# Four elementwise operations moved from GpSimd to VectorE in a gated-recurrence, feed-forward layer on 8 cores

## The edit

Four operations are issued on VectorE (`vop`) and no longer on GpSimd (`gop`). Their place in the program, their operands and their waits stay.

```diff
@@ prefix stage, 24 times, 128x2048 float32
-                tu = gop(lambda E: E.tensor_tensor(out=r1(4, Twin), in0=r1(2, Twin),
+                tu = vop(lambda E: E.tensor_tensor(out=r1(4, Twin), in0=r1(2, Twin),
                                                    in1=r1(3, Twin), op=OP.mult),
                          reads=(tag + "k", tag + "v"), writes=(tag + "u",),
                          wait=[ek[-1], ev[-1], pxq.get("scan0")])
@@ own stage, 8 times, 128x2048 float32
-            tu = gop(lambda E: E.tensor_tensor(out=r1(4, Town), in0=r1(2, Town),
+            tu = vop(lambda E: E.tensor_tensor(out=r1(4, Town), in0=r1(2, Town),
                                                in1=r1(3, Town), op=OP.mult),
                      reads=(tag + "k", tag + "v"), writes=(tag + "u",),
                      wait=[ek[-1], ev[-1], prv.get("scan0")])
@@ own stage, 8 times, 128x2048 to bf16
-            tyl = gop(lambda E, o=ylo(c, Town), h=yhi(c, Town): E.tensor_tensor(
+            tyl = vop(lambda E, o=ylo(c, Town), h=yhi(c, Town): E.tensor_tensor(
                 out=o, in0=r1(0, Town), in1=h, op=OP.subtract),
                 reads=(tag + "q", f"yl{c}"), writes=(f"yl{c}",), wait=[tyh, y4])
@@ feed-forward part of the mixer, 128 times, 128x512 to bf16
-                tf_last = gop(lambda E, o=tflo(hc, gw), i=bc1(gw), h=tfhi(hc, gw):
+                tf_last = vop(lambda E, o=tflo(hc, gw), i=bc1(gw), h=tfhi(hc, gw):
                               E.tensor_tensor(out=o, in0=i, in1=h, op=OP.subtract),
                               reads=("tfl",), writes=("tfl",), wait=[th2])
                 tf_prev = tf_last
```

## The computation

```python
# mixer (h1 = rms-normalised input)
proj = x @ in_proj_w.T
q, k, v, a, g = jnp.split(proj, 5, axis=-1)
q = _rms(q, EPS_FP32)
k = jnp.tanh(k)
a = jnp.clip(jax.nn.sigmoid(a + 2.0), 0.6, 0.9995)
u = k * v
...
def step(state, inp):            # over chunks of 64 positions
    ac, uc = inp
    prefix = jnp.cumprod(ac, axis=1)
    acc = jnp.cumsum(uc / jnp.maximum(prefix, 1e-06), axis=1)
    states = prefix * (state[:, None] + acc)
    return (states[:, -1], states)
...
y = gate * (q * memory) + (1.0 - gate) * v
return y.reshape(B, S, D) @ out_proj_w.T
...
x = x + RES_SCALE * _mixer(h1, in_proj_w, out_proj_w)
h2 = norm2_w * _rms(x, 1e-06)
mlp = jax.nn.silu(h2 @ fc_w.T) @ proj_w.T
return x + RES_SCALE * mlp
```

## The kernel as it stood

| what | value |
|---|---|
| profiled execution, its own time | 8478.87 us |
| span of the slowest core in it | 8477.4 us |
| TensorE matmul busy | 5138.5 us (61%) |
| VectorE busy | 3048.5 us (36%) |
| ScalarE busy | 1169.5 us (14%) |
| GpSimd busy | 399.5 us (5%) |
| line 625, GpSimd, product of the prefix stage, 24 times | 4498 ns each |
| line 845, GpSimd, product of the own stage, 8 times | 4515 ns each |
| line 903, GpSimd, low half of y, 8 times | 4054 ns each |
| line 1054, GpSimd, low half in the feed-forward part, 128 times | 1153 ns each |
| TensorE's waits for line 1054, 4 times | 12.5 us together |
| prefix stage (84 to 3500 us), granted clock | 0.76 |
| own stage (3660 to 4960 us), granted clock | 0.84 |
| mixer's feed-forward part (5211 to 6640 us), granted clock | 0.97 |

### Profiler output for the unedited kernel

The page is one execution under the profiler, slowest core; times in us unless marked ns, Lnnn a source line. Parts: engine busy times, 40 slices in busy tenths (PEclk is TensorE's granted clock), DMA queues, the critical chain, the costliest instruction groups (busy, mean ns, idle before and its releaser), DMA issues.

```text
span 8477.4 us, 61354 instructions; the slowest of 8 cores (8442.9 to 8477.4 us)
## 1 busy us (share of the span) xinstructions
PE 5138.5 (61%) x20995; PEld 2135.9 (25%) x20995; DVE 3048.5 (36%) x4851; ACT 1169.5 (14%) x1521; POOL 399.5 (5%) x220
## 2 busy tenths in 40 slices
PE   3676635766256783257887868998999204442146
PEld 0232202323012330022332333443444101111012
DVE  3444444443434444525354331000000125653343
ACT  2111111111121111211111102010101002230000
POOL 0000000000000000000000000010101000000100
PEclk7788757888578886578887888999999656775567
DMA  1011110111101101030000011322323332221222
GB/s 48 23 48 49 56 45 23 45 45 48 60 14 52 47 20 40 3 74 18 18 15 18 15 60 43 99 92 90 100 90 100 102 111 87 82 82 57 82 71 85
DMA packets 173351, 478.24 MB, mean 56 GB/s; under 512 B 20148, under 2 KB 20472, under 8 KB 160760
## 3 DMA queue, kind: packets, MB, share of 16 engines
q1 hardware_dynamic: 173048, 474.31, 17.6%
HBM read 386.11 MB, written 88.09 MB: 56 GB/s over the span
## 4 chain that ended last, share of the span: by engine, by line
PE 51%; DVE 20%; DMA 13%; ACT 6%; issue 4%; DVEq 4%; SPq 1%; POOL 1%; ACTq 0%; POOLq 0%
PE ps L489 27%; PE ps L1042 8%; PE ps L1075 8%; DVEq L65 3%; DMA AR<-w1T 3%; PE ps L1366 3%; DVE AR L446 3%; DMA AR<-w2T 3%; DMA AR<-sp_h 2%; DVE AR L510 2%; ACT AR L442 2%; PE ps L330 2%; DMA AR<-wipT 1%; PE ps L326 1%; DVE AR L814 1%
## 5 line engine op out<-in xcount | busy, mean ns | idle before, releaser
L489 PE MATMUL ps<-AR 128*128 128x512 bf16 x10752 | 2476.7, 395 | 727.3 <-DVE AR L446 709.6
L489 PEld LDWEIGHTS ps<-AR 128*128 128x128 bf16 x10752 | 1082.9, 101 | 2132.2 <-issue 961.8
L446 DVE TENSOR_TENSOR AR<-AR 128x1024 bf16<-128x1024 f32 x184 | 335.3, 1822 | 2031.6 <-ACT AR L442 2031.6
L1042 PE MATMUL ps<-AR 128*128 128x512 bf16 x3072 | 673.0, 383 | 78.0 <-DVE AR L1024 78.0
L1075 PE MATMUL ps<-AR 128*128 128x512 bf16 x3072 | 670.4, 382 | 12.5 <-POOL AR L1054 12.5
L1366 PE MATMUL ps<-AR 128*128 128x512 bf16 x1024 | 252.9, 416 | 488.3 <-DVE AR L1348 488.3
L1198 PE MATMUL ps<-AR 128*128 128x512 bf16 (+1 forms) x1280 | 304.9, 399 | 393.2 <-DVE AR L1171 313.5
L1079 DVE SCALAR_TENSOR_TENSOR AR<-ps,AR 128x512 f32<-128x512 f32 x32 | 22.1, 692 | 1338.3 <-PE ps L1075 1338.3
L1042 PEld LDWEIGHTS ps<-AR 128*128 128x128 bf16 x3072 | 302.6, 99 | 449.4 <-issue 93.2
L510 DVE RECIPROCAL AR<-AR 128x2048 f32<-128x2048 f32 x32 | 414.5, 12953 | 2.9
L1075 PEld LDWEIGHTS ps<-AR 128*128 128x128 bf16 x3072 | 301.9, 98 | 381.0 <-issue 23.5
(11 more groups left out here) (154 smaller groups left out, 3498.3 us busy)
## 6 DMA issues: line engine op xcount, KB each, us to landing
AR<-wipT SPq DMA_DIRECT2D x112, 512.0 KB, 3.5
AR<-sp_fchi SPq DMA_DIRECT2D x128, 256.0 KB, 2.6
AR<-sp_fclo SPq DMA_DIRECT2D x128, 256.0 KB, 2.9
AR<-sp_prhi SPq DMA_DIRECT2D x128, 256.0 KB, 2.6
AR<-sp_prlo SPq DMA_DIRECT2D x128, 256.0 KB, 2.9
AR<-w1T SPq DMA_DIRECT2D x64, 512.0 KB, 3.7
AR<-w2T SPq DMA_DIRECT2D x64, 512.0 KB, 3.5
sp_h<-AR SPq DMA_DIRECT2D x32, 1024.0 KB, 4.7
```

The costliest lines, as they stand in the source:

```text
L446: tl = vop(lambda E, h=hi, l=lo: E.tensor_tensor(out=l[:, 0:1024], in0=wsf[:, 0:1024], in1=h[:, 0:1024], op=OP.subtract), reads=("wsf",), ...
L489: E.matmul(o, l, r, start=a, stop=z),
L1042: E.matmul(o, l, r, start=a, stop=z),
```

## On the chip

Change in run time: -1.8%.

The changed kernel takes 0.9822 of the time of the kernel before (95% interval 0.9803 to 0.984), so it is 1.8% faster. Its median over all eleven executions is 8328.87 us, and its profiled execution took 8328.83 us against 8478.87 us: 150 us less.

The account below looks back on a forecast made before the run. The prediction took TensorE's wait for VectorE's low half of the a weights, slowed beside GpSimd's product, as the prefix limit. Its terms, 83 + 26 + 13 + 2 = 124 us (1.4%), gave 8498 us, between 8440 and 8560.

Parts of the forecast that it names:

- The starting time: Whole kernel: the time of the kernel before, 8622.18 us, from which the 124 us were subtracted to reach 8498 us.
- The prefix gap: Prefix stage, between v and a projections: VectorE's low-half subtraction returns to 1.23 us, saving 3.44 us per block, 83 us.
- The clock behind the gap: Prefix stage, a projection: a shorter gap costs TensorE less clock, about 1.1 us for each of 24 blocks, 26 us.
- The own stage: ScalarE's q evictions wait for the y subtraction; on VectorE it takes 1.6 us less, 8 times, 13 us.
- The feed-forward handovers: Feed-forward part: its four handovers give 0.5 us each, 2 us.
- The way to a slower end: VectorE, running in order, becomes the limit: all moved work paid there, nothing won, about 8795 us; slower by over 2%: 0.03.

## Looking back

### Why the prediction failed in its time, and what it had right

**The main cause.** The gain came from taking GpSimd's product k*v out of the time in which VectorE makes the low half of the a weights, for which TensorE waits. In the prefix stage that low half took 4.67 us with GpSimd's product beside it and 1.23 us after the change, and the gap ahead of each of the 24 a projections went from 6.78 to 3.34 us. Moving this product alone shortened the prefix stage by 115 us, out of 150 us between the two profiled executions. Leaving it on GpSimd in the changed kernel, but behind the low half, kept the gain (0.9812 of the time before, interval 0.9755 to 0.987, against 0.9822 for the change). It was the overlap that cost, not GpSimd's slower multiplication.

GpSimd's product took 4.50 us with and without the overlap, and VectorE's subtraction, begun 0.91 us after it, ended 1.1 us behind its end; so VectorE waited for GpSimd instead of running beside it at a lower rate. All 24 low halves show it: on the slowest core they took 4.32 to 5.01 us, the longer the sooner they began behind the product's start, and on every core each ended 1.08 or 1.09 us behind the product's end. The Trainium skill, page "SBUF — State Buffer", section "Who interferes with whom", says that VectorE with two inputs from the core's on-chip memory (SBUF) and GpSimd reading it take turns through an exclusive lock, and that the one that issues first keeps it for its whole instruction. The trace agrees: GpSimd was first, 4.498 us, and VectorE took 4.67 us for 1.23 us of work.

**The starting time: the step that failed.** The prediction subtracted its sum of 124 us from 8622.18 us, the median of the two times known of the kernel before, and came to 8498 us with a range from 8440 us; the time was 8328.87 us. The profiled execution beside them had taken 8478.87 us, and the five executions of the kernel before in the ratio took 8460 to 8498 us. From 8478.87 us the same sum gives 8355 us, 26 us (0.3%) above what was measured. This is also the size by which the terms fell short of the 150 us between the two profiled executions. The profile's rows describe the execution of 8478.87 us, so the sum belonged on that one. Two times that both lie over 1.3% above the profiled one should also have widened the range downward.

**The prefix gap, forecast at 83 us: right.** 24 x (6.78 - 3.34) = 83 us, and the product indeed cost nothing on VectorE, which was idle for 23 us behind it. With the clock's part below, it can be measured directly: the 24 stretches from the last eviction of v to the last eviction of a took 725.5 us before and 618.7 us after (mean of the cores), 106.8 us less, where 83 + 26 = 109 us were forecast. With this product alone moved they took 613.3 us, and with it left on GpSimd behind the low half 616.9 us.

**The clock behind the gap, forecast at 26 us: right in size, too simple in kind.** From the start of the a projection to the eviction of its last group it took 23.6 us before, 22.6 us after and 21.0 us in the kernel before with 28 matmuls of no use put into each gap (medians of the six cores whose records are complete). The clock loss went from 2.5 to 1.6 us a block, 0.94 us x 24 = 23 us. The prediction took one gap of 3.1 us from the feed-forward part as the measure for all 24. In truth the gaps of 3.34 us ended in three ways on the slowest core after the change: 5 a projections took 21.0 us, 8 took 22.7 us and 11 took 23.7 to 23.9 us. Those extra matmuls show the clock's price alone: with the gaps filled and all else as before the kernel took 0.9903 of the time (0.9867 to 0.9938). The Trainium skill, page "TensorE: Matmul & The Clock Gate", section "HAM oscillation — how this bites in real kernels", describes TensorE falling to its lower clock in a wait between bursts of matmuls and paying for it again in each loop. The trace agrees: the blocks of the kernel before lost 2.5 us each in this way, those after 1.6 us.

**The own stage, forecast at 13 us: 22.5 us.** ScalarE's evictions of q wait for the low half of y, before and then after:

```profile
3995.14 0.60 ACT L791 ACTIVATE AR<-ps 128x512 f32<-128x512 f32 x1 [4.35 <-POOL AR L903]
```

```profile
3876.63 0.60 ACT L791 ACTIVATE AR<-ps 128x512 f32<-128x512 f32 x1 [2.56 <-DVE AR L903]
```

The low half of y went from 4.05 to 2.29 us, 1.76 us a block where 1.6 were forecast. A block became 2.7 us shorter (156.3 to 153.6 us from one y to the next, mean of the cores), and most of the other 0.9 us is clock, which this term left out: the stretch from the first matmul behind VectorE's reciprocal to the last eviction of k went from 30.9 to 30.3 us, because 11.5 us of it and no longer 12.8 us were at the lower clock. The rest lies in the statistics of q. Windows of one block at the q evictions and the statistics matmuls behind them, before and then after (length; busy us and count of TensorE, weight loads, VectorE, ScalarE and GpSimd; granted clock, DMA share and GB/s):

```profile
3996.30:4002.00 5.70, 3.57 (x4) 0.32 (x4) 1.22 (x1) 5.67 (x9) 0.00 (x0) 0.50 0.00 0
4002.00:4007.00 5.00, 3.57 (x4) 0.37 (x4) 0.21 (x1) 2.02 (x4) 0.00 (x0) 0.50 0.34 105
```

```profile
3877.80:3883.80 6.00, 3.57 (x4) 0.32 (x4) 1.23 (x1) 5.97 (x10) 0.00 (x0) 0.67 0.00 0
3883.80:3886.60 2.80, 1.88 (x4) 0.28 (x4) 0.01 (x1) 1.71 (x3) 0.00 (x0) 1.00 0.63 187
```

The second four float32 matmuls take 1.88 us at the full clock after and 3.57 us at half of it before, and the chain to VectorE's reciprocal runs through them. Not every block wins this: from the end of y to the reciprocal it took 11.3 us before and 11.1 us after, mean of the cores and blocks. With this subtraction alone moved, the stage took 20.8 us less. The own stage's product, the same overlap with another low half, gave at most 2 us (1523.3 us for the stage with it moved too, 1525.0 us without), no more than the stage differs by itself: the low half that it held for 4.69 us is that of the g weights, and TensorE was busy with the a projection meanwhile.

**The feed-forward handovers, forecast at 2 us: 4.4 us.** Each of the four gaps went from 3.1 to 2.6 us, 2 us in all; the other 2 us were not traced further.

**The way to a slower end, VectorE as the limit: did not happen.** The prediction gave 8795 us for the case that all moved work would be paid on VectorE's path. VectorE was idle where the operations landed, and its busy share went from 36 to 37%.

**What stays open.** As the mean of the cores, the prefix stage became 127 us shorter, of which 107 us lie between the last eviction of v and that of a. The other 20 us lie in parts of the stage that the change leaves alone: 8 us in the k and v projections, 4 us where a window ends and the next is loaded, and 8 us in the reload of the own positions. Together these parts took 2937 us before and 2917 us after, but 2929 to 2948 us already in the kernel before and the four experiments on it. Some 12 us of the 20 lie beyond that spread, and no run shows their cause.

### What to carry to other kernels

When an instruction that others wait for takes several times longer at one place than elsewhere in the same form, look at what GpSimd runs beside it; here the group's mean (1822 ns for 1226 ns of work) and one pair of timeline rows gave it away, and for this product one more wait on GpSimd won as much as moving the work (0.9812 of the time before, interval 0.9755 to 0.987, against 0.9822). A gap of TensorE cost its length plus the clock that was lost behind it, here 2.5 us on average for 6.78 us and 1.6 us for 3.34 us, so a term for the clock belongs to the small gaps too. Take the execution that the rows come from as the start of the sum, and let the others tell how wide the range must be.

### What the runs showed of the hardware

- GpSimd's product held VectorE without being held: GpSimd 4.498 us with the overlap and 4.502 us without, VectorE 4.67 us and 1.23 us. VectorE ended 1.08 or 1.09 us behind GpSimd each time, however long the overlap.
- The same gap of 3.34 us ahead of the same 96 matmuls cost 0, 1.7 or 2.8 us of clock, in one execution on one core.
- 28 matmuls of no use in each gap, 672 in all, made the kernel about 1% faster.
